# Two attention and two feed-forward layers on one core: the first feed-forward layer's gate and up products by one level of Strassen in eight of its eleven chunks

## The edit

One level of Strassen's method (in Winograd's form) for the gate and up products of chunks 3 to 10. The weights of a chunk are seen as a 2 x 2 block matrix: gate and up (rows) by two halves of the 512 features (a11, a12, a21, a22); the input as 2 x 2 too: two halves of the features by two halves of the tokens (b11, b12, b21, b22). Instead of eight products of half size there are seven:

- Once, in chunks 0 to 2, four sums of the input are made and split into pairs, `f_twist` 1 to 4 (`summed`, `difference`, `twist_high`, `twist_low`): twelve VectorE instructions and four ScalarE casts of 1,024 columns.
- For each chunk GpSimd makes four sums of the weights (`combine`; one in place, two in the unused second half of the down weights' buffer, one in `more_raw`), which are then split like the others.
- PE makes the seven products (`seven`, each 2 feature blocks x 3 matmuls) in three banks X, Y and Z, some on top of what stands there; ScalarE copies X (`first_sum`), VectorE adds up `second_sum`, `third_sum`, and the up and gate values in the banks, and multiplies them in two steps.
- The down batches of the chunk before stand in two groups, four behind the fifth product and four at the end (two and six in chunk 10).
- The down weights of a chunk are now split last in the chunk before, behind its hidden rows (`down_weights`).

The core of the diff:

```diff
+        more = [pair(ctx, f"f_more{par}", [P, 2 * P]) for par in range(2)]
+        more_raw = sb(ctx, "f_more_raw", [P, 2, 2 * P])
+        first_sum, second_sum = core.normed[:, 0, :], core.normed[:, 1, :]
+        third_sum = sb(ctx, "f_third_sum", [P, HALF])
...
+        def between(c):
+            return 2 if isinstance(c, int) and c >= FULL else 4
+        def seq_p4(c):
+            return seq_seven(c, 5 + between(c))
+        def seq_last_gate(c):
+            return seq_p4(c) + 1 if is_seven(c) else seq_gu(c, 3)
+        def sums_of(c, n):
+            return 5 * c - 15 + n
...
+            def half_product(m, bank, w, x, adds=False):
+                for k in range(2):
+                    mm = product(pe, banks[0:m, bank, :], [s[:, k * m:(k + 1) * m] for s in w], [s[:, k, :] for s in x],
+                                 k == 0 and not adds, k == 1, adds)
+                mm.then_inc(proj_ready, 1)
+            def seven(c, par, turn):
+                m = rows(c)
+                w = [[s[:, n * 2 * m:(n + 1) * 2 * m] for s in gu[par]] for n in range(4)]
+                a11, a12, s1, a22 = w
+                s3, s2 = ([s[:, D + n * 2 * m:D + (n + 1) * 2 * m] for s in dn[par]] for n in range(2))
+                s4 = [s[:, 0:2 * m] for s in more[par]]
+                b11, b21, b22 = ([quarter(s, k, t) for s in xT] for k, t in ((0, 0), (1, 0), (1, 1)))
+                t1, t2, t3, t4 = twist
+                pe.wait_ge(gu_hi, c + 1)
+                pe.wait_ge(gu_lo, c + 1)
+                pe.wait_ge(gate_ready, 2 * c - 1)
+                half_product(m, X, a11, b11)
+                pe.wait_ge(gate_ready, 2 * c)
+                pe.wait_ge(hidden_ready, 2 * c - 1)
+                pe.wait_ge(twist_lo, 2)
+                half_product(m, Y, s2, t2)
+                pe.wait_ge(hidden_ready, 2 * c)
+                half_product(m, Z, s1, t1)
+                pe.wait_ge(copied, c - 2)
+                half_product(m, X, a12, b21, True)
+                pe.wait_ge(twist_lo, 3)
+                pe.wait_ge(sums, sums_of(c, 1))
+                half_product(m, Y, s3, t3, True)
+                down(c - 1, 1 - par, range(0, between(c)))
+                pe.wait_ge(twist_lo, 4)
+                pe.wait_ge(sums, sums_of(c, 2))
+                half_product(m, Y, a22, t4, True)
+                pe.wait_ge(sums, sums_of(c, 3))
+                half_product(m, Z, s4, b22, True)
+                down(c - 1, 1 - par, range(between(c), B))
...
             def weights(c, par, turn):
                 m = rows(c)
+                n = 2 * DC * m
                 act.wait_ge(gu_in[par], DMA * (turn + 1))
                 if not isinstance(c, int) or c >= 2:
-                    act.wait_ge(proj_ready, seq_gu(c - 2, 3) + 1)
-                nc.scalar.copy(gu[par][0][:, 0:2 * DC * m], gu_raw[par][:, 0:2 * DC * m]).then_inc(gu_hi, 1)
+                    act.wait_ge(proj_ready, seq_last_gate(c - 2) + 1)
+                if is_seven(c):
+                    act.wait_ge(w_steps, 4 * c - 10)
+                    nc.scalar.copy(gu[par][0][:, 0:n], gu_raw[par][:, 0:n])
+                    act.wait_ge(w_steps, 4 * c - 9)
+                    nc.scalar.copy(dn[par][0][:, D:D + 4 * m], d_raw[par][:, D:D + 4 * m])
+                    act.wait_ge(w_steps, 4 * c - 8)
+                    nc.scalar.copy(more[par][0][:, 0:2 * m], more_raw[:, par, 0:2 * m]).then_inc(gu_hi, 1)
+                else:
+                    nc.scalar.copy(gu[par][0][:, 0:n], gu_raw[par][:, 0:n]).then_inc(gu_hi, 1)
+            def down_weights(c, par, turn):
...
+            def twist_high(n, step):
+                act.wait_ge(twist_steps, step)
+                nc.scalar.copy(twist[n - 1][0][:, :, :], plain[n - 1][:, :, :]).then_inc(twist_hi, 1)
...
+            def seven(c, par, turn):
+                m = rows(c)
+                act.wait_ge(hidden_ready, 2 * c - 1)
+                act.wait_ge(proj_ready, seq_seven(c, 0) + 1)
+                nc.scalar.copy(first_sum[0:m, :], banks[0:m, X, :]).then_inc(copied, 1)
+                act.wait_ge(bias_in[par], DMA * (turn + 1))
+                act.wait_ge(proj_ready, seq_seven(c, 3) + 1)
+                nc.scalar.activation(gate[0:m, par, 0:HALF], banks[0:m, X, :], ACT.Silu, bias=bias[0:m, par, 0:1])\
+                    .then_inc(gate_ready, 1)
+                if not isinstance(c, int) or c < FULL:
+                    weights(c + 1, 1 - par, turn + par)
+                hid_high(c, par, 0)
+                act.wait_ge(sums, sums_of(c, 5))
+                nc.scalar.activation(banks[0:m, Z, :], banks[0:m, Z, :], ACT.Silu, bias=bias[0:m, par, 0:1])\
+                    .then_inc(gate_ready, 1)
+                hid_high(c, par, 1)
+                if not isinstance(c, int) or c < FULL:
+                    down_weights(c + 1, 1 - par, turn + par)
...
+            def summed(n, k, t):
+                dve.tensor_tensor(plain[n - 1][:, :, :], f32(quarter(xT[0], k, t)), f32(quarter(xT[1], k, t)),
+                                  ALU.add).then_inc(twist_steps, 1)
+            def difference(n, of, less, step):
+                dve.wait_ge(twist_steps, step)
+                dve.tensor_tensor(plain[n - 1][:, :, :], plain[of - 1][:, :, :], plain[less - 1][:, :, :], ALU.subtract)                    .then_inc(twist_steps, 1)
+            def twist_low(n, hi):
+                dve.wait_ge(twist_hi, hi)
+                dve.tensor_tensor(twist[n - 1][1][:, :, :], plain[n - 1][:, :, :], f32(twist[n - 1][0][:, :, :]),
+                                  ALU.subtract).then_inc(twist_lo, 1)
+            def seven(c, par, turn):
+                m = rows(c)
+                up_bias = bias[0:m, par, 1:2]
+                x, y, z = (banks[0:m, n, :] for n in (X, Y, Z))
+                hidden0, hidden1 = hidden[0:m, par, 0:HALF], hidden[0:m, par, HALF:]
+                dve.wait_ge(copied, c - 2)
+                dve.wait_ge(proj_ready, seq_seven(c, 1) + 1)
+                dve.tensor_tensor(second_sum[0:m, :], y, first_sum[0:m, :], ALU.add).then_inc(sums, 1)
+                dve.wait_ge(proj_ready, seq_seven(c, 4) + 1)
+                dve.tensor_tensor(third_sum[0:m, :], y, first_sum[0:m, :], ALU.add).then_inc(sums, 1)
+                dve.wait_ge(bias_in[par], DMA * (turn + 1))
+                dve.wait_ge(hid_lo, 2 * c - 2)
+                dve.wait_ge(sums, sums_of(c, 2))
+                dve.scalar_tensor_tensor(hidden1, z, up_bias, third_sum[0:m, :], ALU.add, ALU.add).then_inc(sums, 1)
+                for b in range(between(c)):
+                    down_batch(c - 1, b)
+                dve.wait_ge(proj_ready, seq_p4(c) + 1)
+                dve.scalar_tensor_tensor(y, y, up_bias, first_sum[0:m, :], ALU.add, ALU.add).then_inc(sums, 1)
+                dve.wait_ge(gate_ready, 2 * c + 1)
+                dve.wait_ge(sums, sums_of(c, 4))
+                dve.tensor_tensor(hidden0, y, gate[0:m, par, 0:HALF], ALU.mult).then_inc(hidden_ready, 1)
+                dve.wait_ge(proj_ready, seq_p4(c) + 2)
+                dve.tensor_tensor(z, z, second_sum[0:m, :], ALU.add).then_inc(sums, 1)
+                down_batch(c - 1, between(c))
+                dve.wait_ge(gate_ready, 2 * c + 2)
+                dve.tensor_tensor(hidden1, z, hidden1, ALU.mult).then_inc(hidden_ready, 1)
+                for b in range(between(c) + 1, B):
+                    down_batch(c - 1, b)
...
+            dve.wait_ge(before.norm.lo_ready, B)
+            summed(1, 0, 0)
+            summed(3, 0, 1)
+            summed(2, 1, 1)
+            difference(1, 3, 1, 2)
+            difference(3, 2, 3, 3)
             dve.wait_ge(before.norm.row_added, B)
             body(1, 1, 0)
...
+            difference(2, 2, 1, 4)
+            summed(4, 1, 0)
+            difference(4, 4, 2, 7)
+            twist_low(1, 1)
+            twist_low(2, 3)
+            body(2, 0, 1)
+            twist_low(3, 2)
+            twist_low(4, 4)
+            loop_rest(dve, seven)
...
+            def combine(c, par, turn):
+                m = rows(c)
+                a11, a12, a21, a22 = (gu_raw[par][:, n * 2 * m:(n + 1) * 2 * m] for n in range(4))
+                s3, s2 = (d_raw[par][:, D + n * 2 * m:D + (n + 1) * 2 * m] for n in range(2))
+                s4 = more_raw[:, par, 0:2 * m]
+                pool.wait_ge(gu_in[par], DMA * (turn + 1))
+                pool.tensor_tensor(s3, a11, a21, ALU.subtract).then_inc(w_steps, 1)
+                pool.tensor_tensor(a21, a21, a22, ALU.add).then_inc(w_steps, 1)
+                pool.wait_ge(w_steps, 4 * c - 10)
+                pool.tensor_tensor(s2, a21, a11, ALU.subtract).then_inc(w_steps, 1)
+                pool.wait_ge(w_steps, 4 * c - 9)
+                pool.tensor_tensor(s4, a12, s2, ALU.subtract).then_inc(w_steps, 1)
+            def weights(c, par, turn):
                 m = rows(c)
                 n = 2 * DC * m
+                if is_seven(c):
+                    combine(c, par, turn)
```

(10 more changed lines are left out.)

94 lines of the change are left out of this document (67 added, 27 removed).

## The computation

```python
def _L0_ffn_ref(hidden_states, w_gate, b_gate, w_up, b_up, w_down, b_down):
    gate = jax.nn.silu(jnp.einsum('bsh,ih->bsi', hidden_states, w_gate) + b_gate)
    up = jnp.einsum('bsh,ih->bsi', hidden_states, w_up) + b_up
    return jnp.einsum('bsi,hi->bsh', gate * up, w_down) + b_down
...
x = x + _L0_xattn_ref(_layernorm(x, axis=-1), ctx_4096, ...)
x = x + _L0_ffn_ref(_layernorm(x, axis=-1), ...)
x = x + _L1_xattn_ref(_layernorm(x, axis=-1), ctx_4096, ctx_4096, ...)
x = x + _L1_ffn_ref(_layernorm(x, axis=-1), ...)
```

## Where the time went without the edit

| what | value |
|---|---|
| median of 3 runs | 1677.63 us (1676.51 to 1677.92) |
| the profiled execution's own time | 1677.39 us |
| its span, first to last instruction | 1675.6 us |
| busy in the span | PE 99%, PEld 86%, DVE 52%, ACT 40%, POOL 41% |
| matmuls | 9,496 |
| granted TensorE clock | 1.00 |
| memory | 71.99 MB read, 2.10 MB written |

### Profiler output for the unedited kernel

One profiled execution on the slowest core, in us unless ns is written; L12 is line 12 of the kernel. 1 busy time (PEld: TensorE's weight loads), 2 busy tenths in 40 slices (PEclk: granted clock), 3 DMA queues, 4 the chain that ended last, 5 costly groups with the idle time before them and its releaser, 6 DMA issues.

```text
span 1675.6 us, 25806 instructions
## 1 busy us (share of the span) xinstructions
PE 1663.7 (99%) x9496; PEld 1444.9 (86%) x9496; DVE 868.6 (52%) x1436; ACT 666.8 (40%) x1795; POOL 688.6 (41%) x505
## 2 busy tenths in 40 slices
PE   9999999999999999999999999999999999999999
PEld 8888888988888888888978887888888888888887
DVE  6543344344443344443463343876656755665775
ACT  7432233222332233222342212565546555554553
POOL 4622343324432243224435333645435544443445
PEclk9999999999999999999999999999999999999999
DMA  6110110111010110101001111011010110000011
...
DMA packets 31331, 74.98 MB, mean 45 GB/s; under 512 B 5824, under 2 KB 10560, under 8 KB 31264
## 3 DMA queue, kind: packets, MB, share of 16 engines
...
HBM read 71.99 MB, written 2.10 MB: 44 GB/s over the span
## 4 chain that ended last, share of the span: by engine, by line
PE 95%; DVE 2%; POOL 1%; ACT 1%; issue 1%; DMA 0%; SPq 0%; DVEq 0%; ACTq 0%; POOLq 0%
PE banks L55 27%; PE banks L57 27%; PE banks L56 27%; PE banks L475 3%; PE banks L1573 3%; PE banks L458 3%; PE banks L467 2%; PE banks L1580 1%; PE banks L207 0%; DVE resid L1292 0%; DMA rawB<-in_x_wB 0%; POOL rstd L179 0%; DVE stats L166 0%; PE banks L521 0%; DVE resid L830 0%
## 5 line engine op out<-in xcount | busy, mean ns | idle before, releaser
L960 POOL TENSOR_TENSOR x_probs<-x_probs,x_inv 128x512 f32<-128x512 f32 x64 | 66.7, 1042 | 447.1 <-DVE x_inv L798 447.1
L2037 POOL TENSOR_TENSOR g_swapped<-g_swapped,rawB 128x512 f32<-128x512 f32 x80 | 103.3, 1294 | 171.7 <-ACT g_swapped L1718 171.6
L639 ACT COPY x_pT<-banks 128x512 f32<-128x512 f32 x64 | 37.5, 587 | 334.6 <-PE banks L467 334.6
L55 PE MATMUL banks<-wtV_hi,cT_lo 128*128 128x256 f32 x512 | 145.2, 284 | 0.0
L57 PE MATMUL banks<-wtV_hi,cT_hi 128*128 128x256 f32 x512 | 144.9, 283 | 0.0
L56 PE MATMUL banks<-wtV_lo,cT_hi 128*128 128x256 f32 x512 | 144.9, 283 | 0.0
L806 DVE COPY x_k<-banks 128x512 f32<-128x512 f32 x60 | 41.5, 692 | 135.7 <-PE banks L57 135.7
L806 DVE COPY x_v<-banks 128x512 f32<-128x512 f32 x60 | 41.5, 692 | 127.9 <-PE banks L57 127.9
L55 PE MATMUL banks<-wtV_hi,g_att_lo 128*128 128x512 f32 x256 | 105.3, 411 | 0.0
L830 DVE TENSOR_TENSOR resid<-banks,resid 128x512 f32<-128x512 f32 x128 | 84.1, 686 | 39.6 <-PE banks L57 39.5
L631 ACT ACTIVATE x_probs<-x_probs,x_top 128x128 f32<-128x128 f32 x256 | 99.2, 390 | 12.1 <-DVE x_top L789 12.1
...
## 6 DMA issues: line engine op xcount, KB each, us to landing
...
```

The source lines that it names most:

```text
L55: pe.matmul(out, w[1], x[0], start=start, stop=False)
L960: pool.tensor_tensor(probs[:, part, :], probs[:, part, :], rows, ALU.mult).then_inc(probs_ready, 1)
L2037: pool.tensor_tensor(part, part, sin[:, :].unsqueeze(1).to_broadcast([P, HB, P]), ALU.mult)\
```

## A guess before measuring

TensorE, busy 99% of the span, was taken to bound the kernel. Savings 10.92 less 2.6 and 0.8 gave 7.5 us off 1677.39, so 1669.9, and with 0.24 for the median 1670.1 us; range 1666.6 to 1673.3.

## Measured

| | before | after |
|---|---|---|
| median of six runs, us | 1677.65 | **1670.53** |
| lowest to highest | 1676.51 to 1678.73 | 1669.76 to 1673.62 |
| profiled execution (span) | 1677.39 (1675.6) | 1669.76 (1668.0) |

What follows compares the result with a forecast made beforehand.

Steps and rivals of the forecast that it cites:

- Part 1: Gate-and-up of chunks 3 to 10: 42 matmuls for 48, each 0.227 us in the steady chunks; 10.92 us saved in all.
- Part 2: Steady chunks 4 to 9: a stage of 15.12 us, every added PE wait met early, so no cost put.
- Steady chunks over 15.3: Sign named beforehand: steady chunks, expected 15.1 us apart, would disprove the no-wait steady stage if longer than 15.3.
- the margin that I had at 2.4 us: GpSimd's queue in a steady chunk: gu_lo ready at 12.7 us, PE needs it at 15.1; 2.4 us spare.
- Part 3: Twisted inputs, chunks 0 to 3: VectorE and GpSimd take turns, PE waits; 2.6 us lost, bounds 0 and 6.
- my two halves: Behind chunk 0: turns of 1.1 us for a VectorE twisted-input instruction and 1.25 for a GpSimd one.
- The 0.5 at chunk 3: Two VectorE instructions behind chunk 2 end at 930.2, second_sum at 930.9; PE wants it at 930.5: 0.5 us.
- Part 4: First down matmul of chunk 10 waits for a late residual add; 0.8 us lost, bounds 0 and 1.5.
- Rival A: Waits from the twisted inputs and at the end are hidden or half as long; 1666.7 to 1667.7 us, chance 0.17.
- B: A steady chunk waits after all, 0.3 to 0.8 us each, on a semaphore chain; 1672 to 1675.7 us, chance 0.10.
- C: GpSimd stays ahead, VectorE's five instructions behind chunk 0 start only at 901.65, PE waits 5.8; 1673.5 us, chance 0.07.
- D: Slower: VectorE's PSUM instructions hold up GpSimd's chain to gu_lo, a chunk takes 17.2 us; 1686 us, chance 0.03.

Runs made afterwards that it cites:

- m1: Changed kernel with one more 128x1024 subtraction (2.41 us) on GpSimd ahead of the gate-up low part in each of chunks 3 to 10; 1671.91 us.
- q1: Changed kernel with GpSimd's row adds in chunk 0 on one column of 512 instead of all; 1668.82 us.
- v1: Changed kernel with only VectorE's wait for the row adds moved, behind the hidden rows of chunk 1; 1669.89 us, ratio 0.9953 to the kernel before.
- low_places: Changed kernel with every tile in another place of SBUF, the phases' own tiles from byte 49280 under the weights; 1659.63 us, ratio 0.9891 to the kernel before.
- pad32_after: Changed kernel with one unused tile of 32 bytes ahead of the phases' own tiles; 1661.26 us, ratio 0.9898 to the kernel before.

## Afterwards

### Why the prediction came out right, point by point

The forecast was 1670.1, the measurement 1670.53. It came out by two misses of opposite sign, not by right terms; that they nearly cancel is luck.

**Part 1, the matmuls: over-sized.** The step that failed is "The added twisted inputs and weight sums stand in SBUF as before; I price a matmul on them like any other." They don't stand as before: they begin 96 bytes beyond a multiple of 128 and the operands that they meet at one, and six matmuls on them take 1.40 us, not 1.36. 30 of the 42 in a chunk so lose 0.0064 each, and the others 0.03 together beside them: 0.23 a chunk and 1.6 in seven chunks. The term was 9.3, not 10.9. The row that says so was on record: the same trace has down matmuls at 0.2329 beside gate-and-up at 0.2269, with the same 512 columns. I took them as two numbers and did not ask which of them the new operands would have. With 32 bytes of padding on both sides the term is as predicted: chunks of 16.32 and 14.96, 1.36 apart, and the stretch 163.84 against 155.11.

The Trainium skill (VectorE: DVE Perf Modes, the section on the TRN2 errata) has 6+N cycles, 0.216 us at 512 columns. The best row of any kernel here is 0.2267, 5% above.

**Part 2, the steady chunk: right in its chains, wrong in its length.** "Steady chunks over 15.3 ... prove me wrong in part 2", I wrote, and they are 15.35. What is wrong is the 0.2269 in "42 x 0.2269 + 5.59", part 1's miss again. No wait appeared, gu_lo came at 12.65 for 12.7, and the margin that I had at 2.4 us measured 2.3 to 2.4 by m1 (the timeline alone shows 2.7; the rest is the way from the last subtraction to the first matmul). Down weights last in a chunk cost nothing that the profile shows; they were not tried alone.

**Part 3, the twisted inputs: mechanism right, size over-sized.** Taking turns is shown by q1 and v1, and the chain (row add, hidden, residual add, down batch 4) was as written. The wait was 1.37 (1.6 from start to start), not 2.1: a turn took 2.2 us and not the 2.35 of my two halves, and five of them ended 11.9 us after chunk 1's start, not 12.4. The 0.5 at chunk 3 did not come: VectorE's last two started at 924.5 and took 1.7 each, second_sum began at 927.9, not 930.2.

The Trainium skill (SBUF — State Buffer, Who interferes with whom) has the second to issue blocked until the first is done; this trace agrees in the main, 2.26 for 1.27 on one side and 2.2 for 1.22 on the other, where the two together would be 2.49.

**Part 4, the end: over-sized.** PE waits 0.55 where I had 0.9, so 0.37 more than before, and not the 0.8 that I took.

**The sum.** 9.3 - 1.6 - 0.4 = 7.3, and 7.39 measured in the stretch, in place of 10.9 - 2.6 - 0.8 = 7.5. Rival A said that the waits are hidden or half as long, and 2.0 of 3.4 is near half. Its time, 1666.7 to 1667.7, missed all the same, because it took the matmuls at 10.9 like the forecast, and because it charged at most 1 us for waits whose half is 1.7. B did not occur, as part 2 shows. C did not: VectorE got its turn from the first instruction. D did not: no PE idle row stands in chunks 3 to 9, and GpSimd's 1.30 and 2.41 are unchanged beside 15 VectorE instructions on banks.

**What would be better.** In both kernels operands meet that lie at different distances from a multiple of 128 bytes. The changed one with its tiles at multiples of 128 takes 1659.6 (low_places) or 1661.3 us (pad32_after), 1.0 to 1.1% under the kernel before; about half of that is had by 32 bytes in the kernel before. pad32_after with v1's later wait was not run.
